# Gate stage with both products of an image in one of two alternating slots of banks

**Trace summary.** The page is one execution under the profiler, slowest core; times in us unless marked ns, Lnnn a source line. Parts: engine busy times, 40 slices in busy tenths (PEclk is TensorE's granted clock), DMA queues, the critical chain, the costliest instruction groups (busy, mean ns, idle before and its releaser), DMA issues. The chain is left out here.

```text
span 768.7 us, 20043 instructions; the slowest of 8 cores (761.9 to 768.7 us)
## 1 busy us (share of the span) xinstructions
PE 676.9 (88%) x8406; PEld 384.9 (50%) x8406; DVE 542.1 (71%) x1024; ACT 399.7 (52%) x683; POOL 130.1 (17%) x114
## 2 busy tenths in 40 slices
PE   5988989789999997998765999899989789999997
PEld 4654434347765553455442445444444355555553
DVE  2465777766689834557785878678734669888886
ACT  2444443338888787775433455655557453333332
POOL 0000464820000000001838111112114100000000
PEclk9997999979999998999885899999989799999999
DMA  7640000000025422000693040400000000000000
GB/s 176 170 122 1 2 1 2 2 1 3 3 74 175 135 62 64 2 2 2 191 140 61 1 64 1 64 2 2 1 1 1 3 2 2 16 2 17 3 16 15
DMA packets 18857, 30.81 MB, mean 40 GB/s; under 512 B 6126, under 2 KB 8048, under 8 KB 18640
## 3 DMA queue, kind: packets, MB, share of 16 engines
q1 hardware_dynamic: 18192, 28.48, 15.8%
q10 hardware_dynamic: 576, 1.05, 0.4%
HBM read 25.90 MB, written 3.55 MB: 38 GB/s over the span
## 5 line engine op out<-in xcount | busy, mean ns | idle before, releaser
L1750 DVE TENSOR_REDUCE mx<-pair 114x1 f32<-114x456 f32 (+3 forms) x188 | 108.4, 609 | 35.9 <-PE pair L1570 17.0
L1731 ACT ACTIVATE prob<-pair 128x684 f32<-128x684 f32 (+5 forms) x144 | 82.8, 597 | 63.9 <-PE pair L1622 41.4
L751 ACT ACTIVATE shared<-front_ps,b 128x514 f32<-128x514 f32 x128 | 82.8, 687 | 41.2 <-issue 20.7
L1940 ACT ACTIVATE V<-pair 128x514 f32<-128x514 f32 x88 | 52.8, 600 | 93.4 <-PE pair L1854 93.4
L1854 PE MATMUL pair<-HN,ex_w 64*64 64x257 f32 x1408 | 99.6, 397 | 0.5 <-ACT V L1940 0.5
L1570 PE MATMUL pair<-k_stack,q_stack 96*114 96x456 bf16 (+3 forms) x240 | 75.9, 350 | 11.3 <-DVE mx L1750 5.8
L577 PE MATMUL front_ps<-XN,w 64*64 64x257 f32 x1024 | 74.2, 393 | 2.5 <-DVE XN L367 1.3
L1971 DVE TENSOR_TENSOR ex_hu<-V,pair 128x514 f32<-128x514 f32 x88 | 60.6, 688 | 13.8 <-PE pair L1854 8.8
L1619 PE MATMUL pair<-q_stack,k_stack 98*128 98x342 bf16 (+8 forms) x288 | 61.8, 287 | 8.0 <-DMA q_stack<-nmT 3.2
L1854 PEld LDWEIGHTS pair<-HN,ex_w 64*64 64x64 f32 x1408 | 47.2, 135 | 43.0 <-DVE ex_hu L1971 29.3
L1983 DVE TENSOR_TENSOR ex_hu<-ex_hu,pair 128x514 f32<-128x514 f32 x88 | 60.8, 691 | 6.0 <-PE pair L1854 3.2
(11 more groups left out here) (241 smaller groups left out, 1231.2 us busy)
## 6 DMA issues: line engine op xcount, KB each, us to landing
V<-sel_rows SPq DMA_DIRECT2D x64, 128.5 KB, 3.5
shared<-in_patches SPq DMA_DIRECT2D x16, 393.5 KB
q_stack<-parts_d SPq DMA_DIRECT2D x24, 128.5 KB, 4.9
parts_d<-part SPq DMA_DIRECT2D x12, 192.8 KB, 7.6
k_stack<-parts_d SPq DMA_DIRECT2D x24, 64.2 KB, 5.4
ex_w<-in_ex_w SPq DMA_DIRECT2D x2, 704.0 KB, 7.2
out<-ex_out ACTq DMA_DIRECT2D x4, 257.0 KB, 2.5
XN<-in_pick SPq DMA_DIRECT2D x1, 1024.0 KB, 7.8
```

What stands on the lines that cost most here:

```text
L751: nc.scalar.activation(gelu_out[:, i % 2, m, q, :, :], S[(4 * i + k) % 2][:, :, 0:CH], ACT.Gelu_apprx_tanh, bias=b1[:, m:m + 1]).then_inc( ...
L1731: nc.scalar.activation(prob[(u // 2) % 3][0:m, 2 * kv:2 * kv + 2, 0:w], ps[n % 2][0:m, :, 0:w], ACT.Exp, scale=0.25).then_inc(expd, 1)
L1750: nc.vector.tensor_reduce(out, places[(NU * x + n) % len(places)][0:TB, 0:nh * w].rearrange("p (h n) -> p h n", h=nh), axis=AX.X, op=ALU.m ...
L1940: nc.scalar.activation(sl[n % 2][:], gp[:, :, 0:CH], ACT.Silu).then_inc(silu_done, 1)
```

**Old kernel.**

| what | value |
|---|---|
| median of 3 runs | 772.93 us (770.3 to 773.3) |
| profiled execution, its own time | 770.53 us |
| profiled execution, span of the slowest core | 768.7 us |
| PE (TensorE) busy | 676.9 us, 88% of the span |
| DVE (VectorE) busy | 542.1 us, 71% |
| ACT (ScalarE) busy | 399.7 us, 52% |
| first to last gate product | 68.9 to 133.3 us |

**Computes.**

```python
g = x @ wg                                   # x: layernorm of h
y = _group_norm(y, gn_weight, gn_bias)       # GROUPS = DIM = 64: one entry in a group
y = y * jax.nn.silu(g)
return y @ wo + bias                         # added to h
...
h = h + _L0_attn_ref(_layernorm(h), ...)     # gate stage (first norm)
h = h + _L0_ffn_ref(_layernorm(h), ...)      # top-k MLP (second norm)
h = h + _L1_attn_ref(_layernorm(h), ...)     # recurrence over the images (third norm)
h = h + _L1_ffn_ref(_layernorm(h), ...)      # attention and experts
```

**Change tried.** The gate and the output product of image r both go to S[r % 2]. The gate waits for the addition of image r-2, the output product only for the SiLU. Own images are centred by 64x64 blocks. The last sums of the third norm are made ahead of the first spread, three images of them as soon as those are squared. At the end of the recurrence some products and copies change places, and the additions of the hidden states go from VectorE to GpSimd.

```diff
+        def last_sums(pe):
+            done = sum(not on_vector(r) for r in range(B))
+            for images, count in ((range(TILES_ - 1), done - 1), (range(TILES_ - 1, TILES_), done)):
+                pe.wait_ge(squared_late[2], count)
+                for q in range(2):
+                    for j in images:
+                        last = nc.tensor.matmul(S[3][32 * j:32 * j + 32, q, 0:CH], average[:, GROUP // TILES_ - 1, :],
+                                                XN[:, B - TILES_ + j, q, :], start=False, stop=True)
+            last.then_inc(summed[2], 1)
...
         def centre_own(pe, r, n):
-            mm2(nc, S[3], centre, R[:, r, :, :]).then_inc(centred[n], 1)
+            for q in range(2):
+                for h in range(2):
+                    last = nc.tensor.matmul(S[3][rows(h), q, 0:CH], centre[rows(h), rows(h)], R[rows(h), r, q, :], start=True, stop=True)
+            last.then_inc(centred[n], 1)
...
                 def gate(r):
-                            last = nc.tensor.matmul(S[0][rows(h ^ q), q, 0:CH], wg[rows(h), :], XN[rows(h), r, q, :],
+                            last = nc.tensor.matmul(S[r % 2][rows(h ^ q), q, 0:CH], wg[rows(h), :], XN[rows(h), r, q, :],
...
                 def gated_out(r):
-                            last = nc.tensor.matmul(S[1][rows(h), q, 0:CH], (wo if own(r) else woc)[rows(h ^ q), :],
+                            last = nc.tensor.matmul(S[r % 2][rows(h), q, 0:CH], (wo if own(r) else woc)[rows(h ^ q), :],
...
                 for r in range(B + 1):
                     if r < B:
                         pe.wait_ge(normed[0], r + 1)
-                        if r >= 1:
-                            pe.wait_ge(silu_done, r)
+                        if r >= 2:
+                            pe.wait_ge(y_added, r - 1)
                         gate(r)
...
                     if r >= 1:
                         pe.wait_ge(silu_done, r)
-                        if r >= 2:
-                            pe.wait_ge(y_added, r - 1)
                         gated_out(r - 1)
...
                 pe.wait_ge(mlp_read, B)
+                last_sums(pe)
                 spread_it(pe, 0, 2, BO)
-                sums(pe, B // TILES_ - 1, 2)
...
                 def own_variance(r):
                     for q in range(2):
-                        last = nc.tensor.matmul(own_slot[r][:, q, :], cst["average"], own_sq[r][:, q, :], start=True, stop=True)
+                        for h in range(2):
+                            last = nc.tensor.matmul(own_slot[r][rows(h), q, :], cst["average"][rows(h), rows(h)],
+                                                    own_sq[r][rows(h), q, :], start=True, stop=True)
...
-                centre_sum(BO - 1)
-                for r in range(1, BO):
+                centre_residual(BO - 1)
+                own_variance(1)
+                centre_state(BO - 1)
+                for r in range(2, BO):
                     own_variance(r)
...
             def _(act):
-                    nc.scalar.activation(silu[r % 2][:], S[0][:, :, 0:CH], ACT.Silu).then_inc(silu_done, 1)
+                    nc.scalar.activation(silu[r % 2][:], S[r % 2][:, :, 0:CH], ACT.Silu).then_inc(silu_done, 1)
...
             def _(pool):
+                for r in range(BO):
+                    pool.wait_ge(hid_swapped, 2 * r + 2)
+                    pool.wait_ge(own_ready, 2 * r + 1)
+                    nc.gpsimd.tensor_tensor(R[:, r, :, :], R[:, r, :, :], hid[r], op=ALU.add).then_inc(h_added, 1)
...
             def _(dve):
-                    nc.vector.scalar_tensor_tensor(stream(i), S[1][:, :, 0:CH], (ab if own(i) else abc)[:, 0:1], stream(i),
+                    nc.vector.scalar_tensor_tensor(stream(i), S[i % 2][:, :, 0:CH], (ab if own(i) else abc)[:, 0:1], stream(i),
...
                 for r in range(BO):
                     swap_hidden(r)
-                    copy_centred(r)
                     if r == BO - 1:
                         keep_variance(0)
-                    add_hidden(r)
+                    copy_centred(r)
                 for r in range(1, BO):
+                    if r == BO - 1:
+                        dve.wait_ge(rs_done[2], 3)
+                        nc.vector.tensor_tensor(HN[:, 0, :, :], XO[:, 0, :, :], HN[:, 0, :, :], ALU.mult)
                     keep_variance(r)
-                dve.wait_ge(rs_done[2], 3)
-                nc.vector.tensor_tensor(HN[:, 0, :, :], XO[:, 0, :, :], HN[:, 0, :, :], ALU.mult)
```

More of the change, by code:

```diff
@@ L616, in _, with centre_residual @@
                 pe.wait_ge(mlp_read, B)
+                last_sums(pe)
                 spread_it(pe, 0, 2, BO)
-                sums(pe, B // TILES_ - 1, 2)
-                def centre_sum(r):
+                def centre_residual(r):
                     if r < 2:
@@ L630, in centre_sum, with centre_state @@
                     last.then_inc(own_ready, 1)
+                def centre_state(r):
                     pe.wait_ge(own_ready, 2 * r + 1)
@@ L678, in _ @@
                     if i > FIRST:
-                        centre_sum(i - FIRST - 1)
+                        centre_residual(i - FIRST - 1)
+                        centre_state(i - FIRST - 1)
                     if i > FIRST + 2:
@@ L967, in copy_centred @@
                     nc.vector.tensor_copy(XO[:, r, :, :], own_slot[r]).then_inc(own_copied, 1)
-                def add_hidden(r):
-                    dve.wait_ge(hid_swapped, 2 * r + 2)
-                    nc.vector.tensor_tensor(R[:, r, :, :], R[:, r, :, :], hid[r], ALU.add).then_inc(h_added, 1)
                 def keep_variance(r):
```

**After the run.** New time over old: 1.0156, so slower.

The changed kernel took 785.76 us in the median (782.0 to 795.5), the kernel before on the same chip 772.58 us (770.3 to 773.3). The ratio is 1.0156 with a 95% interval of 1.0114 to 1.0198: the change costs about 12 us. The ratios here leave out executions in which the cores of one die ran at a lower clock than the others; medians that hold one are said with their range.

The account below looks back on a forecast made before the run. The prediction took the gate stage's loop between engines, with TensorE in order, as the bound: 11.5+3-1-0.9, about +13 us, giving 786 us, between 778 and 796; chance of slower by over 0.5% 0.89.

Parts of the forecast that it names:

- The chain up to image 20: Gate stage: gate to scaling, scaling, addition and TensorE's release in sequence, 2.54 us a step, about 11.5 us more over fifteen images.
- The last images: End of the gate stage: scaling stands behind the addition, 2.08 against some 1.7 us a step, about 3 us over eight images.
- The third norm: Between first spread and recurrence's first product: sums of 1.94 us leave, the scaling must still end, 0.9 us comes back.
- The tail of the recurrence: End of the recurrence: the moves of products, copies and additions roughly cancel.
- the 64x64 blocks of the own images: Stage's start: blocks stream as many columns in as many passes, at most 1 us gained.
- first rival: Gate stage: early additions already meet the new wait, only hidden sums count, some 5 us, 767 us; faster by over 0.5%: 0.06.
- second rival: TensorE: idling more, it could be granted a lower clock and lose more; no size or chance of its own given.

**Why the prediction was right.**

The main cause of the loss of some 12 us: in the gate stage TensorE now waits, ahead of an image's gate product, for VectorE's addition of the image two before. The output product behind that addition was issued only one step earlier, and in the traces TensorE starts nothing that stands behind a waiting product (an output product whose SiLU had ended at 90.78 us started at 92.33, after the gate that had waited until 91.88). So gate, spread, scaling and addition run one after the other. The stage grew from 67.7 to 83.2 us. With only that wait added to the kernel before, slots untouched, the stage took 83.3 us and the kernel 1.0163 times as long; with the gate part undone and all the rest kept, the ratio was 1.0007. The forecast named this wait and this chain; some of its terms were off, and that the total came out so near is partly luck.

- **The chain up to image 20.** Forecast as 0.94 + 0.69 + 0.75 + 0.16 = 2.54 us a step (gate to scaling, scaling, addition, release of TensorE) from rows of the kernel before; measured 0.93 + 0.61 + 0.75 + 0.14 = 2.43 us. The scaling counted 0.08 us too much, as the addition behind it starts 0.61 us after it and not after its full 0.69. From image 6 to image 21 the fifteen steps cost 38.30 - 26.49 = 11.8 us on the slowest cores where 11.5 were forecast, and this agreement is luck: the shorter chain alone makes about 9.9 us, and two steps of 3.36 and 3.38 us, each in 3.4 us of half clock (1.2 GHz), put 1.9 us on top. On four of the eight cores only one step was lengthened so. With the addition ahead of the scaling on VectorE, and the output product ahead of the spread on TensorE, the step was 2.05 us and the stage 74.8 us: the scaling then ran beside the next gate, so it had stood in the chain. The Trainium skill says in "PSUM — Partial Sum Buffer", Engine vs sequencer instructions, that VectorE's queue is a strict FIFO and that matmuls start in program order; the traces here agree (the addition follows the scaling by 0.61 us with no idle time, and the output product of 92.33 us started behind the gate of 91.88).
- **The last images.** Forecast 2.08 us a step, measured 2.06. From the gate product of image 21 to the last one it was 25.3 us against 21.6 on the slowest cores, 3.7 us where 3 were forecast.
- **Left out: the first images.** From the first gate product to that of image 6 it was 17.6 us against 16.0 on the slowest cores; the forecast had no term for these 1.6 us.
- **The third norm.** Sums moved ahead of the first spread: forecast 0.9 us back, measured 14.3 - 13.1 = 1.2 us.
- **The tail of the recurrence.** Moved products, copies and additions, forecast even: 43.8 and 44.0 us for the recurrence, 411.6 and 412.2 us from there to the end.
- **Missed: the 64x64 blocks of the own images.** Forecast was a gain of at most 1 us at the stage's start. Instead each of the four own images in the first stage takes 0.2 us longer, as the rows in the last section show, and the gate stage begins later: at 67.7 us on average over the 24 cores of the three profiled executions with whole products (64.2 to 72.1), at 70.1 over the 24 with blocks (65.1 to 73.8). Much of these 2.4 us goes with the granted clock up to that point, 0.96 on average with whole products and 0.94 with blocks: half the time at half clock, an estimate of what it cost, is 2.6 us and 4.3 us, a difference of 1.7 us. The 0.7 us that are left fit the four own images at 0.2 us each. Whether the blocks brought about the lower clock, or patches that arrive from memory at varying times, stays open, as the blocks were not tried alone.
- **Missed: time given back after the stage.** From the last addition to the MLP's last first-layer product the changed kernel is 3.0 us shorter in the median of the cores (27.1 + 132.8 against 25.6 + 131.3). It goes with the granted clock. In the 15 us from the MLP's first product it was 0.81 in the kernel before (core 5) and 0.89 in the changed one (core 1), as the rows below show, and in the stretch between the last addition and that product 0.92 and 1.00. On three cores of the changed kernel, the two slowest among them, the clock in that stretch was 0.88, and there the two stretches took 28.0 + 131.3 us, only 0.6 us less than before. Why the clock differed stays open.

```profile
163.10:178.10 15.00, 14.41 (x212) 9.76 (x213) 8.44 (x38) 10.32 (x16) 0.00 (x0) 0.81 0.01 3
```

```profile
178.80:193.80 15.00, 14.00 (x224) 9.82 (x228) 8.73 (x40) 10.38 (x16) 0.00 (x0) 0.89 0.01 2
```

So the total, forecast as 786 us and measured as 785.76, is nearer than its terms. In the medians of the cores the gate stage's 14.5 us came as 15.5, and of the two misses one (a later start, +3.8 us between the two executions) hides the other (-3.0 us). Between the slowest cores, which set the time, the sum is another: start +2.9, gate stage +16.7, up to the MLP's last first-layer product -0.4, third norm -2.0, recurrence +0.2, end -2.5, together 14.9 us of span (768.7 to 783.6).

The forecast's first rival was that the additions come early enough for the new wait to be met already. It fails on the count of steps: a wait for image r-2 sounds like two steps of slack, but its output product is issued in step r-1. Its price, some 5 us for the sums that would be hidden, was worked out from no row. The second rival, a lower clock for a TensorE that idles more, came true in small part: the two long steps above are 1.9 us of the gate stage's loss on the slowest core.

**What to carry to other kernels.**

Before a wait is moved ahead of an instruction on an in-order engine, find the step in which that engine issues the work that the wait is for; if it is the step just before, everything between becomes one chain, and two alternating buffers give no overlap. Add up that chain from the start times in the trace (product to product, not durations) and compare it with the step as it is now. Where the chain can't be avoided, put what others wait for first in each engine's order: here that took 8.4 us off the stage, some of it by the clock, and 6 to 7 us off the kernel.

**What the runs showed of the hardware.**

Products on 64x64 blocks between whole products took as long as the whole products that they replace, and the weight load behind them waited longer. The timeline of the first stage, before (core 5): the whole product of an own image and the token product that follows it, whose weight load starts without a gap.

```profile
17.36 0.73 PEld L95 LDWEIGHTS front_ps<-R,centre 128*128 128x128 f32 x4 [0.28 <-issue]
17.39 1.11 PE L95 MATMUL front_ps<-R,centre 128*128 128x257 f32 x4
...
18.12 0.84 PEld L95 LDWEIGHTS front_ps<-shared,wtokc 98*128 98x128 f32 x4
...
19.24 0.73 PEld L95 LDWEIGHTS front_ps<-R,centre 128*128 128x128 f32 x4 [0.28 <-issue]
```

The same after (core 0), with the own image in four 64x64 blocks:

```profile
16.01 0.63 PEld L388 LDWEIGHTS front_ps<-R,centre 64*64 64x64 f32 x8 [0.33 <-issue]
16.02 1.09 PE L388 MATMUL front_ps<-R,centre 64*64 64x257 f32 x8
...
17.03 0.73 PEld L95 LDWEIGHTS front_ps<-shared,wtokc 98*128 98x128 f32 x4 [0.39 <-issue]
...
18.10 0.63 PEld L388 LDWEIGHTS front_ps<-R,centre 64*64 64x64 f32 x8 [0.33 <-issue]
```

The products themselves last as long (1.11 and 1.09 us), but the weight load after the blocks now waits 0.39 us where it waited none, and an image takes 18.10 - 16.01 = 2.09 us instead of 19.24 - 17.36 = 1.88. The Trainium skill says in "TensorEngine Tiling (Array Packing)", Key Properties, that changing the tiling mode drains TensorE; the gap of 0.39 us on the way back to whole products agrees with it, and it is as long at 19.11 us, where the profile names VectorE's addition as the releaser:

```profile
19.11 0.73 PEld L95 LDWEIGHTS front_ps<-shared,wtokc 98*128 98x128 f32 x4 [0.39 <-DVE HC L853]
```
